# The first group of a CIN kernel in two halves over two DMA queues, its weights issued behind the ids, and a new order of GpSimd's gathers and products

**Profile.** One profiled execution on the slowest core, in us unless ns is written; L12 is line 12 of the kernel. 1 busy time (PEld: TensorE's weight loads), 2 busy tenths in 40 slices (PEclk: granted clock), 3 DMA queues, 4 the chain that ended last, 5 costly groups with the idle time before them and its releaser, 6 DMA issues.

```text
span 664.1 us, 11748 instructions
## 1 busy us (share of the span) xinstructions
PE 633.3 (95%) x2502; PEld 457.1 (69%) x2502; DVE 547.1 (82%) x1357; ACT 483.7 (73%) x1695; POOL 404.6 (61%) x490
## 2 busy tenths in 40 slices
PE   0589999999999999999999999999999999999998
PEld 0257767777777777777777777777777777766563
DVE  2468888988898989898989889888989898888741
ACT  0347868787878778787878787877778787986742
POOL 5778877776858494858576776858492531122420
PEclk9999999999999999999999999999999999999999
DMA  7464242314140404031221314140404000600000
GB/s 214 110 168 103 59 117 46 93 15 125 14 124 9 127 7 128 7 100 36 66 71 42 95 18 119 14 123 9 129 7 130 2 5 0 239 5 1 0 1 0
DMA packets 66834, 44.52 MB, mean 67 GB/s; under 512 B 47457, under 2 KB 50401, under 8 KB 66546
## 3 DMA queue, kind: packets, MB, share of 16 engines
q1 hardware_dynamic: 61682, 42.85, 22.3%
q0 software_dynamic: 5120, 1.32, 2.9%
HBM read 40.89 MB, written 1.94 MB: 64 GB/s over the span
## 4 chain that ended last, share of the span: by engine, by line
PE 84%; POOL 7%; DVE 3%; issue 3%; DMA 2%; SPq 1%; ACT 0%; DVEq 0%; POOLq 0%
PE y L482 20%; PE y L483 19%; PE y L484 19%; PE ps_x L469 12%; PE y L490 5%; POOL rows L789 4%; POOL xb L684 2%; PE y L558 2%; PE y L537 2%; DVE acc L718 2%; DVE acc L727 1%; PE y L579 1%; PE y L569 1%; PE y L567 1%; PE y L568 1%
## 5 line engine op out<-in xcount | busy, mean ns | idle before, releaser
L625 ACT ACTIVATE y<-y,embs 128x128 f32<-128x128 f32 x1286 | 351.7, 354 | 69.8 <-PE y L484 68.2
L482 PE MATMUL y<-w_hi,x_hi 128*128 128x512 f32 (+1 forms) x640 | 301.6, 471 | 2.7 <-issue 1.6
L718 DVE SCALAR_TENSOR_TENSOR acc<-y,embs,acc 128x128 f32<-128x128 f32 x954 | 270.2, 345 | 15.8 <-PE y L484 0.5
L727 DVE TENSOR_TENSOR acc<-y,acc 128x512 f32<-128x512 f32 x322 | 222.0, 690 | 48.2 <-ACT y L625 32.8
L483 PE MATMUL y<-w_lo,x_hi 128*128 128x512 f32 (+1 forms) x640 | 247.6, 387 | 0.0
L484 PE MATMUL y<-w_hi,x_lo 128*128 128x512 f32 (+1 forms) x640 | 246.5, 385 | 0.0
L789 POOL DMA_INDIRECT rows<-in_table,idx x160 | 153.6, 960 | 55.7 <-issue 40.4
L482 PEld LDWEIGHTS y<-w_hi,x_hi 128*128 128x128 f32 x640 | 120.2, 188 | 56.0 <-issue 11.8
L483 PEld LDWEIGHTS y<-w_lo,x_hi 128*128 128x128 f32 x640 | 120.5, 188 | 44.0 <-issue 21.9
L803 POOL TENSOR_TENSOR halves<-acc 128x256 f32<-128x256 f32 x64 | 47.2, 737 | 148.8 <-DVE acc L718 135.8
L484 PEld LDWEIGHTS y<-w_hi,x_lo 128*128 128x128 f32 x640 | 120.2, 188 | 24.0
(11 more groups left out here) (59 smaller groups left out, 219.9 us busy)
## 6 DMA issues: line engine op xcount, KB each, us to landing
xb<-xt SPq DMA_DIRECT2D x112, 234.0 KB
xa<-xt SPq DMA_DIRECT2D x16, 234.0 KB
rows<-in_table,idx POOLq DMA_INDIRECT x160, 2.5
outer<-in_w SPq DMA_DIRECT2D x1, 2496.0 KB, 13.4
xb<-in_w SPq DMA_DIRECT2D x1, 2496.0 KB, 10.5
embd<-embs SPq DMA_DIRECT2D x128, 10.0 KB
xt<-rows SPq DMA_DIRECT2D x80, 20.0 KB, 1.6
emb_t<-xt SPq DMA_DIRECT2D x16, 78.0 KB
```

Source lines behind the costliest of these rows:

```text
L482: nc.tensor.matmul(o[:, 0:n], hi, w_hi[:, c], start=True, stop=False)
L625: last = nc.scalar.mul(to[:, c], ps[:, c], embs[:, par, t, f:f + 1])
L718: nc.vector.scalar_tensor_tensor(out=a[:, c], in0=ps[:, c], scalar=embs[:, par, t, f:f + 1], in1=a[:, c], op0=ALU.mult, op1=ALU.add).then_ ...
L727: nc.vector.tensor_tensor(a[:, 0:n], ps[:, 0:n], a[:, 0:n], ALU.add).then_inc(s_chain, 1)
```

**Old kernel.**

| quantity | before |
|---|---|
| time, median of 3 runs | 669.97 us (668.79 to 670.13) |
| profiled execution: its time, its span | 666.01 us, 664.1 us |
| TensorE matmul busy | 633.3 us (95%) |
| VectorE busy | 547.1 us (82%) |
| ScalarE busy | 483.7 us (73%) |
| GpSimd busy | 404.6 us (61%) |
| chain of work that ended last | TensorE 84%, GpSimd 7%, VectorE 3%, issue 3% |
| granted TensorE clock | 1.00 in every slice |

**Computes.**

```python
B, NF, D, H = 512, 39, 16, 128
e = stack([tbl_f[ids[:, f]] for f in range(39)], axis=1)        # (512, 39, 16)

def cin(X0, Xi, W, b):                                          # W: (128, 39 * Fi)
    return einsum('hjk,bjd,bkd->bhd', W.reshape(H, 39, Fi), X0, Xi) + b[None, :, None]

X1 = cin(e, e, W0, b0);  X2 = cin(e, X1, W1, b1);  X3 = cin(e, X2, W2, b2)
z = concatenate([X1.sum(2), X2.sum(2), X3.sum(2), dense_ctx], axis=1)
h = maximum(z @ W_top1 + b_top1, 0)                             # 400 -> 512
h = maximum(h @ W_top2 + b_top2, 0)                             # 512 -> 256
y = h @ W_top3                                                  # (512, 1)
```

**Patch.** Group 0 is taken in two halves of 16 samples. The ids of the halves come first on SyncE's queue; `w0a`, `w0b` and `w1` (now in two pieces) are issued by ScalarE once those ids have landed. Each half has five gathers, twelve copies to `xt` (eight by SyncE, four by ScalarE) and its own fetches (of the first half's `xb`, four by SyncE and three by ScalarE). The first half's products stay on VectorE; the second half's are on GpSimd, and its transposes (`H`), first layer (`I`) and x1 (`J`) stand among the slots of group 0. The last parts of the split of `w1` come behind the first half's x1. GpSimd no longer gathers group 2 ahead of the loop; its gathers and products are reordered in all groups, with orders of their own for groups 0, 1 and 2, and groups 0 to 3 are written out. In groups 0 to 2 SyncE issues the next diagonal ahead of the copies and fetches.

```diff
 MIDDLE = dict(m=[1.4 + 4.6 * c for c in range(NCH)], x1=(29.6, 30.6), o=[21, 30, 40, 50], e=24.5,
-              n=[4.5, 14.5, 24.5, 34.5], g=[3 + 1.5 * i for i in range(QF)], p=[20 + 2.2 * c for c in range(NCH)],
-              q=[], r=[12.5, 22.5, 32.5, 42.5], kinds=KINDS)
-FIRST = dict(MIDDLE, m=[9 + 3.2 * c for c in range(NCH)], q=[0.1 * c for c in range(NCH)],
-             g=[13, 15, 17, 19, 23, 25, 27, 29, 33, 34], p=[35 + 0.5 * c for c in range(NCH)])
+              n=[4.5, 14.5, 24.5, 34.5], g=[(13 + i, 5 + i, 2) for i in range(5)] + [(23 + i, i, 3) for i in range(5)],
+              p=[(3 + c, 2 + c, 1) for c in range(5)] + [(34 + c, c, 2) for c in range(2)],
+              r=[12.5, 22.5, 32.5, 42.5], kinds=KINDS, h=None)
+FIRST = dict(MIDDLE, m=[26.5 + 1.5 * c for c in range(NCH)], x1=(36.3, 37.3),
+             h=dict(e=7, e_act=8, p=[1 + 0.5 * c for c in range(NCH)], m=[10.5 + 0.9 * c for c in range(NCH)],
+                    x1=(16.8, 17.6)),
+             g=[(13 + i, i, 2) for i in range(5)] + [(33 + i, 5 + i, 2) for i in range(5)],
+             p=[(23 + c, c, 1) for c in range(NCH)])
+SECOND = dict(MIDDLE, m=[15.5 + 2.2 * c for c in range(NCH)],
+              g=[(3 + i, i, 2) for i in range(4)] + [(23 + i, 4 + i, 2) for i in range(6)]
+              + [(33 + i, i, 3) for i in range(3)],
+              p=[(11 + 0.5 * c, c, 1) for c in range(2)] + [(13 + c, 2 + c, 1) for c in range(5)])
+THIRD = dict(MIDDLE, m=[7.4 + 3.6 * c for c in range(NCH)],
+             p=[(3 + c, c, 1) for c in range(5)] + [(13 + c, 5 + c, 1) for c in range(2)]
+             + [(34 + c, c, 2) for c in range(2)],
+             g=[(15 + i, 3 + i, 2) for i in range(4)] + [(23 + i, 7 + i, 2) for i in range(3)]
+             + [(26 + i, i, 3) for i in range(5)])
...
         @block.sync
         def _(sp):
+            sp.dma_start(ids_h_sb[:, :, :].rearrange("p h i -> p (h i)"), ids_h).then_inc(s_ids_h, 16)
+            sp.dma_start(first_h_sb[:, :], first_h).then_inc(s_ids_h, 16)
             sp.dma_start(ids_sb[:, :], ids).then_inc(s_ids, 16)
             sp.dma_start(first_sb[:, :], first_row).then_inc(s_ids, 16)
...
-            sp.dma_start(w0a_raw, w0a).then_inc(s_w0, 16)
-            sp.dma_start(w0b_raw, w0b).then_inc(s_w0, 16)
-            sp.dma_start(w1_raw, w1).then_inc(s_w1, 16)
...
+            def spread_half(h):
+                for q in range(EQ):
+                    sp.dma_start(half_rows(h, 19 + q * EF, EF),
+                                 rows[q * HB:(q + 1) * HB, 0, h * EF:(h + 1) * EF, :]).then_inc(s_xt_h[h], 16)
+            def fetch_half(h):
+                cols = slice(h * HC, (h + 1) * HC)
+                sp.dma_start(emb_t[0:NF, 0, cols],
+                             bass.AP(xt.tensor, h * HC + 19 * B * D, [[B * D, NF], [1, HC]])).then_inc(s_embt_h[h], 16)
+                sp.dma_start(xa[0:PP, 0, cols], half_pairs(h, 19, 0)).then_inc(s_ab_h[h][0], 16)
+                for c in range(NCH if h else ACT_FETCH):
+                    sp.dma_start(xb[0:PP, 0, c, cols], half_pairs(h, XBASE[c], 1)).then_inc(s_ab_h[h][c], 16)
...
+            def body(g, par):
+                early = isinstance(g, int) and g < 3
+                if early:
+                    next_diagonal(g, par)
+                if there(g + 2):
+                    sp.wait_ge(s_rows[par], loads(g, par, 16 * QF) + 16 * QF)
+                    sp.sem_inc(s_sp_passed)
+                    spread(g + 2, par)
+                    sp.wait_ge(s_xt, count(g, 96, 2 * 96))
+                    sp.sem_inc(s_sp_passed)
+                    sp.wait_ge(s_l0, count(g, NCH, NCH))
+                    sp.sem_inc(s_sp_passed)
+                    sp.wait_ge(s_unit, count(g, 1, 1))
+                    sp.sem_inc(s_sp_passed)
+                    fetch(g + 2, par)
+                if not early:
+                    next_diagonal(g, par)
+            for h in range(2):
+                sp.wait_ge(s_rows_h[h], 16 * EF)
+                spread_half(h)
+                sp.wait_ge(s_zero, 1)
+                sp.wait_ge(s_xt_h[h], 12 * 16)
+                fetch_half(h)
             sp.wait_ge(s_rows[1], 16 * QF)
             spread(1, 1)
-            sp.wait_ge(s_xt, 2 * 96)
-            fetch(1, 1)
             sp.wait_ge(s_embs, 1)
             diagonal(0, 0)
...
+            def transposes_half(h):
+                pe.wait_ge(s_embt_h[h], 16)
+                ps = ps_x1 if h else y[YB - 1]
+                for t in range(2 * h, 2 * h + 2):
+                    last = nc.tensor.transpose(ps[:, t * NJ:(t + 1) * NJ], emb_t[0:NJ, 0, t * P:(t + 1) * P],
+                                               ident[0:NJ, 0:NJ])
+                last.then_inc(s_unit if h else s_unit_h, 1)
+            def first_layer_half(h, c):
+                cols = slice(h * HC, (h + 1) * HC)
+                ps = ps_x1[:, cols] if h else y[0][:, cols]
+                if h and c == 0:
+                    pe.wait_ge(s_embs, 1)
+                pe.wait_ge(s_prod_h[h], c + 1)
+                nc.tensor.matmul(ps, w0s[0:PP, c, :], xb[0:PP, 0, c, cols], start=(c == 0),
...
-            pe.wait_ge(s_w1hi, 6)
-            for i in range(5):
-                nc.tensor.matmul(y[i], ident[:, :], w1_raw[:, 0:512], start=True, stop=True)
-            transposes(0, 0, y[YB - 1])
+            pe.wait_ge(s_w1hi, 5)
+            for i in range(4):
+                nc.tensor.matmul(y[1 + i], ident[:, :], w1_raw[:, 0:512], start=True, stop=True)
+            transposes_half(0)
...
+            def second_copies(h):
+                act.wait_ge(s_rows_h[h], 16 * EF)
+                for q in range(4, EQ):
...
+                    act.dma_start(half_rows(h, (q - 4) * EF, n),
+                                  rows[q * HB:(q + 1) * HB, 0, h * EF:h * EF + n, :]).then_inc(s_xt_h[h], 16)
+            act.wait_ge(s_ids_h, 32)
+            act.dma_start(w0a_raw, w0a).then_inc(s_w0, 16)
+            act.dma_start(w0b_raw, w0b).then_inc(s_w0, 16)
+            half = 20 * H
+            act.dma_start(w1_raw[:, 0:half], w1[:, 0:half]).then_inc(s_w1[0], 16)
+            act.dma_start(w1_raw[:, half:], w1[:, half:]).then_inc(s_w1[1], 16)
+            second_copies(0)
             act.wait_ge(s_const, 7 * 16)
             nc.scalar.mul(bias[:, 2:4], bias[:, 0:2], float(D))
-            act.wait_ge(s_w1, 16)
-            for k in range(NS):
-                c = slice(k * 512, k * 512 + len(fields_of(k)) * H)
-                nc.scalar.copy(w_hi[:, c], w1_raw[:, c]).then_inc(s_w1hi, 1)
-            fields_out(0, 0, y[YB - 1])
-            x1_out(0, 0)
-            body(0, 0)
-            body(1, 1)
-            with act.Fori(0, 5) as pair:
-                body(pair * 2 + 2, 0)
-                body(pair * 2 + 3, 1)
+            act.wait_ge(s_w1[0], 16)
+            high_parts(0, 5)
+            act.wait_ge(s_xt_h[0], 12 * 16)
+            for c in range(ACT_FETCH, NCH):
+                act.dma_start(xb[0:PP, 0, c, 0:HC], half_pairs(0, XBASE[c], 1)).then_inc(s_ab_h[0][c], 16)
+            second_copies(1)
+            act.wait_ge(s_w1[1], 16)
...
-            for k in range(NS):
-                dve.wait_ge(s_w1hi, k + 1)
-                c = slice(k * 512, k * 512 + len(fields_of(k)) * H)
-                nc.vector.tensor_tensor(w_lo[:, c], w1_raw[:, c], w_hi[:, c].bitcast(F32),
-                                        ALU.subtract).then_inc(s_w1lo, 1)
+            low_parts(0, 5)
             for c in range(NCH):
-                dve.wait_ge(s_ab[0][c], 32 if c == 0 else 16)
-                product(nc.vector, 0, c).then_inc(s_prod_first, 1)
-            x1_low(0, 0)
-            body(0, 0)
-            body(1, 1)
-            with dve.Fori(0, 5) as pair:
-                body(pair * 2 + 2, 0)
-                body(pair * 2 + 3, 1)
+                dve.wait_ge(s_ab_h[0][c], 32 if c == 0 else 16)
+                product_half(nc.vector, 0, c).then_inc(s_prod_h[0], 1)
+            low_parts(5, 6)
+            x1_low_half(0)
...
             def body(g, par):
-                for own, (kind, i, _) in POOL_ORDER[body_of(g)]:
-                    if kind == "G" and there(g + 3):
-                        gather(g + 3, 1 - par, i)
-                    elif kind == "P" and there(g + 2):
-                        pairs(g + 2, par, i)
-                    elif kind == "Q":
-                        pairs(g + 1, 1 - par, i)
+                for own, (kind, i, ahead) in POOL_ORDER[order_of(g)]:
+                    of, of_par = g + ahead, par if ahead % 2 == 0 else 1 - par
+                    if kind == "G" and there(of):
+                        gather(of, of_par, i)
+                    elif kind == "P" and there(of):
+                        pairs(of, of_par, i)
+                    elif kind == "I":
...
+                        pool.wait_ge(s_ab_h[1][i], 32 if i == 0 else 16)
+                        product_half(nc.gpsimd, 1, i).then_inc(s_prod_h[1], 1)
                     elif kind == "R" and there(g if own else g - 1):
```

(245 more changed lines are left out.)

25 lines of the change are left out of this document (18 added, 7 removed).

**Outcome.** Change in run time: +1.4%.

The changed kernel took 679.13 us in the median of 4 runs (678.01 to 679.67) against 669.43 us of the kernel before: a ratio of 1.0143 with a 95% interval of 1.0123 to 1.0162. It is slower by 9.7 us, where 4 us less had been forecast.

The account below looks back on a forecast made before the run. TensorE was taken to set the end from its first slot at 40.28 us. The terms 7.1 - 3.2 - 0.5 + 0.4 take about 4 us off 669.97; forecast 665.8 us, 8 times in 10 between 661.5 and 669.3.

Parts of the forecast that it names:

- The earlier start: Before group 0's first slot: half the gathers and fewer fetch issues start TensorE near 33 us, 7.1 us earlier.
- the sum by number of issues: SyncE's queue before the first slot: copies six to eight, plus 1.0 us; `xb` issues seven to four, minus 2.5.
- 1.5 had been set aside: Way to the first slot: 1.5 us taken back, as fifth gather and first copies land while the weights stream.
- The second half's first layer, 3.2 us: TensorE after the start: seven half products at 0.43 us cost 3.0 us, two transposes 0.2.
- The wait of an outer product on its sums, 0.4 us won: GpSimd's steady groups: the one 0.8 us wait may go; 0.4 us counted as gain.
- The four terms: Whole kernel: 7.1 - 3.2 - 0.5 + 0.4, about 4 us off 669.97.
- The 0.5 us of stall beside the last low parts of the weights: Group 0's first slots: VectorE also runs these parts; with seven banks of slack, 0.5 us of stall.
- The step that failed: GpSimd: its new order should leave the steady groups as they are, with 11 us free in 40.
- The strongest way to slower: Groups 0 to 2: SyncE queueing delays GpSimd's products; TensorE stalls some 6 us, about 672 us; slower by over 0.2%: 0.13.

**Why the prediction was wrong.**

**Main cause.** In group 2, the changed kernel delivers the operands of group 4 too late, and TensorE waits 4.91 us in group 3 for the first product of group 4 and then runs 4.6 us at a granted clock of 0.50 (1.2 GHz): ten slots take 16.35 us instead of 8.98, a loss of 7.4 us out of the 10.3 us by which the last slot came later. Two parts of the change do it together. The diagonal of group 3 was put ahead of the copies of group 4 on SyncE's queue, which holds them to 144.6 us, and the last gathers of group 4 came to end at 140.4 us. With the diagonal back behind the copies the kernel took 676.5 us and still waited 2.60 us; with the gathers earlier it took 678.3 us and still waited 4.71 us; with both the wait was gone, the ten slots took 8.98 us again, and the kernel took 670.45 us against 667.97 us of the kernel before (a ratio of 1.0053 in place of 1.0143). That removes the main loss, but the kernel is still no faster than before, since group 0 had spent the earlier start by itself.

**The earlier start: right.** The first slot was put near 33 us, 7.1 us earlier; it came at 32.43 us, 7.85 us earlier. Half-width fetches cost SyncE as much to issue as full ones (seven in 5.90 us either way), so the sum by number of issues held. Some of the closeness is luck: between the last gather and the first copy 2.2 us were lost where 1.5 had been set aside, and the gathers and the way from the last fetch to the first slot each won some 0.6 us more than their terms.

**The second half's first layer, 3.2 us: right in size.** The seven slots between which the seven half products stand took 7.90 us, from 39.69 to 47.59 us; at 0.69 us each they would take 4.83, so the products cost 3.07 us, 0.44 each. The two transposes cost about 0.45 us, where 0.2 was put.

**The wait of an outer product on its sums, 0.4 us won: about right.** The wait of 0.83 us is gone; group 1, in which it stood, took 36.42 us instead of 36.69. The four terms add up to 3.8 us, which gives 666.2 us; the forecast of 665.8 took a little more.

**The 0.5 us of stall beside the last low parts of the weights: mis-sized, and elsewhere.** The first ten slots show no stall (7.26 us, the two transposes in them; before, 7.63 us with one first-layer product in them). But VectorE reached the second half's x1 only at 50.88 us, and TensorE waited 1.85 us for it. Then the clock was at 0.50 for 3.4 us, which cost 1.6 us by comparison with an execution in which it did not fall, and at the end of the group TensorE waited 1.47 us for the x1 of group 1. Group 0 took 44.12 us from its first slot to that of group 1 instead of 35.30: 8.8 us, where 3.7 were in the sum. About 3.5 of them are the second half's work, 4.9 the two waits and the clock, and some 0.4 are not traced. That spent the whole lead. Moving x1 and its matmuls earlier removed the 1.85 us wait but made the group only 0.3 us shorter than in an execution without the fall of the clock, as the first product of group 1 was then waited for (0.86 us). Whether the last low parts of the weights had any share in the waits is not shown.

**The step that failed.** The prediction said that GpSimd's new order should leave the steady groups as they are, since GpSimd has 11 us free in 40. For the steady groups that was right: from group 4 to the last slot the difference stays between 10.30 and 10.35 us. But the sum had nothing for groups 1 to 3 either, and these are not steady: there a shorter lead of the gathers, an in-order queue and a fixed place at which TensorE asks decide. The copies of group 4 were issued at 107.01 us before the change and at 144.75 us after it. Free time on the average over a group says nothing of when an operand is there. The diagonal's move ahead of the copies had no term in the sum at all; it takes 5.2 us of the queue and begins only when the `embs` of the next group exist. By the late gathers and the diagonal together, group 3 lost 7.4 us in its first ten slots. Another 1.9 us went in group 2, of which 1.07 us were one wait for a product of group 3; the other 0.8 are not traced.

**The strongest way to slower** was named in the right words, copies and diagonals queued on SyncE and in-order products behind them, but was put in groups 0 to 2 at about 6 us, for 672 us, with a chance of 0.13 for any slower outcome. It came largest in group 3, with the operands of group 4, and with a clock loss that the price left out.

The Trainium skill, page "DMA: Bandwidth & Descriptors", section "Anatomy of one DMA — SWDGE (gpsimd) path", says that DMA engines don't wait on semaphores and that such a wait happens on the issuing sequencer before dispatch. The traces agree: in the run with three gathers earlier, whose last gather ended at 133.35 us, the copies were still issued at 143.12 us, 0.12 us behind the last diagonal: SyncE's sequencer had waited 20.0 us for the `embs` that the diagonals need. (The section describes a DMA of GpSimd's; this one was SyncE's.)

The same page, section "Rules for kernel authors", says that spreading DMAs over issuing engines saves only sequencer issue time. The trace agrees on the issue time: ScalarE's three fetches were issued from 20.81 to 23.99 us beside SyncE's four from 22.37 to 25.79 us, and from SyncE's first fetch to the end of its last the first half took 4.92 us, where the whole group 0 took 7.40 before.

**What to carry to other kernels.**

When an order is changed for a few groups at the start, follow each group's operands there from gather to first use, on every in-order queue, and don't price it by free time in a steady group. If two delays run side by side, taking away one shows little: test both together before a suspect is cleared. A wait of TensorE of some microseconds costs more than its length when the granted clock falls behind it.

**What was not expected of the hardware.**

The same wait of about 1.85 us near 50 us was followed by a granted clock of 0.50 for 3.4 us in two profiled executions (the changed kernel, and with the diagonal moved back) and by no fall in two others (1.00 with the gathers earlier, and with both edits). What decided it is not shown.

The low stretch that came with a wait in group 3 does not follow the wait's length either. It was 6.8 us with waits of 4.91 us (the changed kernel), 4.71 us (gathers earlier) and 2.60 us (diagonal moved back), and 3.4 us with the longest wait, 5.35 us (second half's x1 earlier). What it costs is half of the part that TensorE works through: 4.91 us of wait and 4.6 us at half clock make 7.2 of the 7.4 us lost, 2.60 us and 6.4 us make 5.8 of 5.9. That is why halving the wait won only 1.5 us.
